# Router logits of the last three groups taken from turned x1 with a centred, scaled router, in a fused adaLN, gated attention and mixture-of-experts block

### What is the reference?

```python
x = x + ga * attention(layernorm(x) * (1 + ca) + sa)      # x1
h = layernorm(x) * (1 + cb) + sb                          # h2
logits = h @ Wg + bg
probs = softmax(logits)
gate_vals, exp_idx = top_k(probs, 2)
gate_vals = gate_vals / sum(gate_vals)
eidx = exp_idx.T.reshape(-1)
oh = one_hot(eidx, 8)
pos = sum((cumsum(oh, axis=0) - oh) * oh, axis=-1)
keep = pos < capacity
...
h = gelu(einsum('ecd,edf->ecf', buf, W1) + b1)            # buf: the rows gathered for each expert
ye = einsum('ecf,efd->ecd', h, W2) + b2
out = x + gb * sum of the two experts' rows, each times its gate
```

### What does the change do?

For groups 13, 14 and 15 TensorE turns x1 itself, without waiting for its normalisation, and multiplies it by a router that has been scaled by 1 + cb and centred over the 256 features; VectorE multiplies the result by the group's rstd and adds a constant row (sb times the router, plus the bias). The centred router is made once by TensorE and ScalarE, in place of TensorE's filler matmuls (`spin_attention`). GpSimd makes h2 of all groups. The position matmuls move to another PSUM bank, and 12 of those of the first part now stand behind the last logits. The gates of all tiles are made on VectorE with a reciprocal, between the first `ohlo` pieces, and leave in one DMA, where GpSimd made them in two parts with pow and two DMAs. The split of the first half of W1, and part of the ranking of the first part, stand earlier on ScalarE and VectorE. VectorE waits for the row stores later.

```diff
+        MBT = sb("MBT", [P, 2, KD, P], F32, ramp)
+        cmat = sb("cmat", [P, 2, P], F32, ramp)
+        wcb = sb("wcb", [P, KD, E], F32, ramp)
+        wc = sb("wc", [P, KD, E], F32, ramp)
+        c3 = sb("c3", [P, E], F32, ramp)
...
-        LAST_H2 = GROUPS - 2
+        SHORT = GROUPS - 3
+        LASTB = B - 1
+        assert SHORT // GPB == LASTB
...
-            for part, ts in enumerate(GATE_PARTS):
-                sp.wait_ge(s_gates, 3 * part + 3)
-                sp.dma_start(rows_t[:, ts, 2 * D:], gates[:, ts, :]).then_inc(s_gateout, 16)
+            sp.wait_ge(s_gates, 3)
+            sp.dma_start(rows_t[:, :, 2 * D:], gates[:]).then_inc(s_gateout, 16)
...
+                root = rs_last[:] if (kind, g) == ("h", GROUPS - 1) else rs[g % 2][:, k]
+                pool.tensor_tensor(root, ve[g % 2][:, k], neghalf[:, k], ALU.pow).then_inc(s_root, 1)
+
+            def centring_blocks():
+
+                pool.wait_ge(s_modps, 3)
+                pool.tensor_scalar(cmat[:, 0, :], ident[:], -1.0 / D, None, ALU.add).then_inc(s_cmat, 1)
+                pool.memset(cmat[:, 1, :], -1.0 / D).then_inc(s_cmat, 1)
...
+            def last_h2_normed(g):
+
+                q = g % 2
+                root = rs_last if g == GROUPS - 1 else rs[q][:, KIND["h"]]
+                pool.wait_ge(s_root, g - GROUPS + 4)
+                for t in range(TG):
+                    pool.tensor_scalar(xn2[q][:, t, :], x1[q][:, t, :], mv[q][:, KIND["h"], t, 0:1], root[:, t:t + 1],
+                                       ALU.subtract, ALU.mult).then_inc(s_xn2, 1)
...
-            def gate_pairs(part):
-
-                ts = GATE_PARTS[part]
-                pool.wait_ge(s_exp, part + 1)
-                pool.tensor_scalar(rm["se"][:, ts], rm["ex"][:, ts], 1.0, None, ALU.add).then_inc(s_gates, 1)
-                pool.wait_ge(s_gates, 3 * part + 1)
-                pool.tensor_tensor(gates[:, ts, 0], rm["se"][:, ts], minus1[:, ts], ALU.pow).then_inc(s_gates, 1)
-                pool.wait_ge(s_gates, 3 * part + 2)
-                pool.tensor_tensor(gates[:, ts, 1], rm["ex"][:, ts], gates[:, ts, 0], ALU.mult).then_inc(s_gates, 1)
-
-            for part in range(2):
-                gate_pairs(part)
+            for g in range(SHORT + 1, GROUPS):
+                last_h2_normed(g)
+                h2_scaled(g)
+                h2_shifted(g)
...
             pool.wait_ge(s_zero, 16)
-            pool.wait_ge(s_gateout, 16 * 2)
+            pool.wait_ge(s_gateout, 16)
...
+            def router_scaled():
+
+                act.wait_ge(s_mbt, 1)
+                act.wait_ge(s_modps, 3)
+                act.wait_ge(s_small, 16 * 5)
+                act.activation(MBT[:].rearrange("p j k n -> p (j k n)"), psum[:, BX, :], ACT.Copy).then_inc(s_mbts, 1)
+                act.wait_ge(s_mbts, 1)
+                for k in range(KD):
+                    act.activation(wcb[:, k, :], rw[:, k, :], ACT.Identity, scale=MBT[:, 0, k, 0:1]).then_inc(s_wcb, 1)
+
+            def router_centred():
+
+                act.wait_ge(s_wcps, 1)
+                act.activation(wc[:].rearrange("p k e -> p (k e)"), psum[:, BX, 64:64 + KD * E], ACT.Copy).then_inc(s_wc, 1)
+
+            def gate_exp():
+
+                act.wait_ge(s_dl, 1)
+                act.activation(rm["ex"][:], rm["dl"][:], ACT.Exp).then_inc(s_exp, 1)
...
                 if has(s + 1):
                     h_rows(s + 1)
                 if s == GROUPS - 1:
+                    first_w1_hi(0)
                     gate_of(s)
...
             h2_turned(GROUPS - 4)
+            router_scaled()
             y_affine(GROUPS - 1)
             last_z_hi()
-            for i in range(KD):
-                first_w1_hi(i)
             h2_turned(GROUPS - 3)
+            router_centred()
             h2_turned(GROUPS - 2)
             h2_turned(GROUPS - 1)
+            act.activation(warm[:], ident[:, 0:1], ACT.Exp).then_inc(s_warm, 1)
 
             act.wait_ge(s_rc, 12)
             act.activation(iob[:, 0:P, :], io[:].unsqueeze(2).broadcast_to([P, P, PAIR]), ACT.Copy).then_inc(s_iob, 1)
             act.activation(iob[:, P:, :], io[:, 0:NC].unsqueeze(2).broadcast_to([P, NC, PAIR]), ACT.Copy, bias=float(P))\
                 .then_inc(s_iob, 1)
-            for part, ts in enumerate(GATE_PARTS):
-                act.wait_ge(s_dl, part + 1)
-                act.activation(rm["ex"][:, ts], rm["dl"][:, ts], ACT.Exp).then_inc(s_exp, 1)
+            first_w1_hi(1)
+            gate_exp()
             for i in range(2):
                 first_w2_hi(i)
 
+            act.wait_ge(s_warm, 1)
...
+            def turn_x1(g):
+
+                pe.wait_ge(s_x1, g + 1)
+                if g > SHORT:
+                    pe.wait_ge(s_h2Ts, g)
+                turn(turned_at(g), x1[g % 2], g % 2).then_inc(s_h2T, 1)
+
+            def turn_mod_rows():
+
+                pe.wait_ge(s_mb, 16)
+                for j, row in enumerate((2, 1)):
+                    for k in range(KD):
+                        n = j * KD + k
+                        last = pe.transpose(psum[:, BX, n * P:(n + 1) * P], MB[:, LASTB, row, k * P:(k + 1) * P], ident[:])
+                last.then_inc(s_mbt, 1)
+
+            def centre_router():
+
+                pe.wait_ge(s_cmat, 2)
+                pe.wait_ge(s_wcb, KD)
+                for m in range(KD):
+                    for k in range(KD):
+                        pe.matmul(psum[:, BX, 64 + m * E:64 + (m + 1) * E], cmat[:, int(k != m), :], wcb[:, k, :],
+                                  start=(k == 0), stop=(k == KD - 1))
+                for k in range(KD):
+                    mm = pe.matmul(psum[:, BX, 80:80 + E], MBT[:, 1, k, :], rw[:, k, :], start=(k == 0),
+                                   stop=(k == KD - 1))
+                mm.then_inc(s_wcps, 1)
+
             def logits(g):
 
+                w = rw if g < SHORT else wc
                 pe.wait_ge(s_h2Ts, g + 1)
+                if g == SHORT - 1:
+                    pe.wait_ge(s_mbts, 1)
+                if g == SHORT:
+                    pe.wait_ge(s_wc, 1)
+                if g == GROUPS - 2:
+                    pe.wait_ge(s_yn, TG * GROUPS)
                 for t in range(TG):
                     for k in range(KD):
                         mm = pe.matmul(logits_at(g)[:, t * E:(t + 1) * E], h2T[g % 2][:, k, t * P:(t + 1) * P],
-                                       rw[:, k, :], start=(k == 0), stop=(k == KD - 1))
+                                       w[:, k, :], start=(k == 0), stop=(k == KD - 1))
                 mm.then_inc(s_lg, 1)
...
-            def spin_attention(n, b):
-
-                for _ in range(n):
-                    pe.matmul(psum[:, b, :], whi[:, 0, 0, 0:P], whi[:, 0].rearrange("p k d -> p (k d)"), start=True,
-                              stop=True)
...
                     outputs_of(s - 1)
 
-            pe.wait_ge(s_h32, KD * GROUPS)
-            spin_attention(7, BX)
-            turn_yn(GROUPS - 1)
-            spin_attention(1, BX)
-            outputs_of(GROUPS - 2)
...
-            last_outputs()
-            logits(GROUPS - 4)
-            turn_h2(GROUPS - 3)
-            pe.wait_ge(s_x1, GROUPS - 1)
-            pe.wait_ge(s_yn, TG * GROUPS)
+            pe.wait_ge(s_h32, KD * GROUPS)
+            turn_mod_rows()
+            turn_x1(SHORT)
+            pe.wait_ge(s_y, GROUPS)
             pe.wait_ge(s_rc, 12)
             pe.wait_ge(s_ohd, 1)
-            pe.matmul(psum[:, BY, :].rearrange("p (j e) -> p j e", e=E), onesb[:],
+            pe.matmul(psum[:, BP, :].rearrange("p (j e) -> p j e", e=E), onesb[:],
                       none[:].unsqueeze(1).broadcast_to([P, J, E]), start=True, stop=False)
             ahead_in_tile(0, 0)
-            positions(0, range(0, 3))
-            logits(GROUPS - 3)
-            positions(0, range(3, 10))
-            turn_h2(GROUPS - 2)
-            positions(0, range(10, 13))
+            positions(0, range(0, 5))
+            turn_yn(GROUPS - 1)
+            positions(0, range(5, 6))
+            outputs_of(GROUPS - 2)
+            logits(SHORT - 1)
+            centre_router()
+            last_outputs()
+            turn_x1(GROUPS - 2)
+            logits(SHORT)
+            turn_x1(GROUPS - 1)
             logits(GROUPS - 2)
-            turn_h2(GROUPS - 1)
-            positions(0, range(13, 16))
             logits(GROUPS - 1)
-            positions(0, range(16, TA))
+            positions(0, range(6, TA))
 
             pe.wait_ge(s_ohd, 2)
...
+                if g == SHORT + 2:
+                    v.wait_ge(s_h2T, SHORT + 1)
                 v.tensor_tensor(x1[q][:], X[:, TG * g:TG * g + TG, :], bank(BO if g < GROUPS - 1 else BG), ALU.add)\
                     .then_inc(s_x1, 1)
+
+            def router_constant():
+
+                v.wait_ge(s_wcps, 1)
+                v.wait_ge(s_wc, 1)
+                v.tensor_tensor(c3[:], psum[:, BX, 80:80 + E], rb[:], ALU.add).then_inc(s_c3, 1)
+
+            def short_logits_in(g):
+
```

(156 more changed lines are left out.)

### Where does the old version spend its time?

The page is one execution under the profiler, slowest core; times in us unless marked ns, Lnnn a source line. Parts: engine busy times, 40 slices in busy tenths (PEclk is TensorE's granted clock), DMA queues, the critical chain, the costliest instruction groups (busy, mean ns, idle before and its releaser), DMA issues.

```text
span 600.6 us, 12096 instructions
## 1 busy us (share of the span) xinstructions
PE 576.9 (96%) x4320; PEld 547.6 (91%) x4321; DVE 449.8 (75%) x1053; ACT 264.0 (44%) x478; POOL 337.4 (56%) x357
## 2 busy tenths in 40 slices
PE   8989999999889999999999999999999999999993
PEld 7788899999769999899899999999989989998993
DVE  3698888898788968787766797777688865687643
ACT  4666766776440624444241371334253433144300
POOL 3558887787546634466535756445657464442333
PEclk9999999999997999999999999999999999999998
DMA  7366752343324927545634845744764662332223
GB/s 245 109 182 183 234 194 76 103 158 106 110 52 124 300 36 192 116 81 134 152 60 80 233 91 100 204 89 79 166 163 88 152 166 32 66 72 28 27 29 36
DMA packets 55035, 72.79 MB, mean 121 GB/s; under 512 B 9132, under 2 KB 46132, under 8 KB 54840
## 3 DMA queue, kind: packets, MB, share of 16 engines
q0 software_dynamic: 17488, 31.16, 26.6%
q1 hardware_dynamic: 36376, 39.16, 20.7%
q10 hardware_dynamic: 1104, 1.58, 0.8%
HBM read 47.84 MB, written 24.04 MB: 120 GB/s over the span
## 4 chain that ended last, share of the span: by engine, by line
PE 66%; DVE 7%; issue 2%; POOL 2%; ACT 1%; DVEq 0%; ACTq 0%; POOLq 0%
PE psum L339 20%; PE psum L341 20%; PE psum L340 20%; PE psum L1182 3%; DVE glo L1786 2%; PE psum L1148 1%; DVE W1lo L1769 1%; DVE ghi L1784 1%; PE psum L942 1%; PE psum L1108 1%; PE psum L1001 1%; DVE ohlo L1659 1%; DVE yu L1754 1%; ACT hThi L865 0%; POOL xn L582 0%
## 5 line engine op out<-in xcount | busy, mean ns | idle before, releaser
L665 POOL DMA_INDIRECT out<-yb,sidx x77 | 122.1, 1586 | 172.6 <-DVE yb L1758 140.7
L874 ACT ACTIVATE g<-psum,b1c 128x512 f32<-128x512 f32 (+2 forms) x168 | 102.1, 612 | 127.4 <-PE psum L341 123.7
L339 PE MATMUL psum<-W2hi,ghi 128*128 128x256 f32 (+1 forms) x536 | 151.9, 283 | 0.7 <-DVE yu L1754 0.7
L341 PE MATMUL psum<-W2hi,glo 128*128 128x256 f32 (+1 forms) x536 | 151.5, 283 | 0.0
L340 PE MATMUL psum<-W2lo,ghi 128*128 128x256 f32 (+1 forms) x536 | 151.1, 282 | 0.0
L339 PE MATMUL psum<-hThi,W1hi 128*128 128x384 f32 (+3 forms) x344 | 120.1, 349 | 0.3 <-issue 0.2
L341 PE MATMUL psum<-hThi,W1lo 128*128 128x384 f32 (+3 forms) x344 | 117.8, 342 | 0.0
L340 PE MATMUL psum<-hTlo,W1hi 128*128 128x384 f32 (+3 forms) x344 | 117.7, 342 | 0.0
L650 POOL DMA_INDIRECT xg<-token_rows,gidx x80 | 92.8, 1160 | 29.6 <-issue 29.0
L1786 DVE TENSOR_TENSOR glo<-g,ghi 128x512 fp32r<-128x512 f32 (+2 forms) x168 | 100.6, 599 | 5.8
L339 PEld LDWEIGHTS psum<-W2hi,ghi 128*128 128x128 f32 (+1 forms) x536 | 101.0, 188 | 1.5 <-DVE yu L1754 1.3
(11 more groups left out here) (190 smaller groups left out, 976.3 us busy)
## 6 DMA issues: line engine op xcount, KB each, us to landing
W1raw<-w SPq DMA_DIRECT2D x8, 1024.0 KB, 5.9
W2raw<-w SPq DMA_DIRECT2D x8, 1024.0 KB, 6.0
X<-x SPq DMA_DIRECT2D x16, 256.0 KB, 3.1
out<-x SPq DMA_DIRECT2D x16, 256.0 KB, 2.3
token_rows<-GB SPq DMA_DIRECT2D x16, 256.0 KB, 3.3
token_rows<-h SPq DMA_DIRECT2D x16, 256.0 KB, 2.5
out<-zeros SPq DMA_DIRECT2D x1, 1280.0 KB, 5.7
xg<-token_rows,gidx POOLq DMA_INDIRECT x80, 4.2
```

The source lines that it names most:

```text
L339: eng.matmul(dst, lh, rh, start=(i == 0), stop=False)
L341: mm = eng.matmul(dst, ll, rh, start=False, stop=(i == n - 1))
L665: pool.indirect_dma_start(out=out, out_offset=bass.IndirectOffsetOnAxis(ap=sidx[:, e, t:t + 1].bitcast(U32), axis=0), in_=yb[:, t, :], in_ ...
L874: act.activation(g32[m % NG][:, 0:n], psum[:, m % 4, 0:n], ACT.Gelu_apprx_tanh, bias=b1c[:, e, m:m + 1]).then_inc(s_gelu, 1)
```

### How long did it take before?

| | before |
|---|---|
| median of 3 runs | 602.84 us (602.45 to 603.18) |
| profiled execution, its own time | 602.34 us |
| span of the profiled execution | 600.6 us |
| TensorE busy | 576.9 us (96%) |
| VectorE busy | 449.8 us (75%) |
| ScalarE busy | 264.0 us (44%) |
| GpSimd busy | 337.4 us (56%) |
| mean granted TensorE clock | 0.991 |

### What happened to the run time?

The kernel now needs 1.2% more time.

| | before | after |
|---|---|---|
| median | 602.94 us (602.45 to 603.18, 4 runs) | 610.52 us (609.08 to 611.91, 4 runs) |
| ratio | | 1.0124, 95% interval 1.011 to 1.0138: 1.2% slower, clear of the noise |
| span of the profiled execution | 600.6 us | 607.3 us |
| mean granted TensorE clock | 0.991 | 0.982 |

What follows compares the result with a forecast made beforehand. Bound by one chain from the last group's x1 through logits, positions and index table to the first gather, then full TensorE: -5 (logits) +1.6 (positions) +0.4 (gates) +3.5 (store) = +0.5, giving 603.2 us, range 600.6 to 605.6.

Steps and rivals of the forecast that it cites:

- the last logits come about 5 us earlier: End of the logits chain: normalisation leaves the path between x1 and the turn; last LG at 164.1 instead of 169.0 us.
- the twelve position matmuls behind the last logits give 1.6 us back: Logits to positions: twelve matmuls instead of two, 0.2 us each; posb moves from 173.5 to about 170.1 us.
- the gates are ready 6.9 us behind them: VectorE after posb: gates stand behind the third one-hot piece, ready at 177.0 us, no earlier than 177.3 before.
- a 32 KB store takes 5 to 6.4 us: Gates store before the first gather: one 32 KB store takes 5 to 6.4 us, landing at 182 to 183.5.
- the gather therefore starts 0 to 1.5 us later than before: First gather, at 183.0 us before: waiting for the gates store, it starts between 0 and 1.5 us later.
- TensorE, idle before the first rows, may run the first expert products at half clock: Experts' products: the clock 0.50 stretch after idling may slide into them, costing up to 2.7 us.
- forecast +0.4: Positions to index table: gate work between the one-hots adds 0.4 us.
- forecast +3.5: Index table to first gather: waiting for the gates store adds 3.5 us to the sum.
- The strongest other side: First gather: large store lands as fast as small ones, gather 2 to 3 us sooner, 600.2 us; faster had 0.28.

### Why was the prediction wrong?

The main cause of the loss of 7.6 us (602.94 to 610.52 us) is that the gates became the last thing the first gather waits for. They stand behind three one-hot pieces on VectorE and leave in one 32 KB store, which was issued at 179.5 us and landed 6.9 us later, at 186.3, while the index table was ready at 181.1. With the gates made and stored ahead of the positions, and all else of the change kept, the kernel took 603.13 us. With only the gates moved to VectorE and into one late store in the kernel before, and nothing else of the change, it took 610.19 us, 1.25% more than before, where the whole change costs 1.24%. In its profile 1.5 us of this stood beside a fall of TensorE's clock, which the profile of the whole change has not, so the near equality is partly luck, but some 6 us are the gates' own by that estimate. The two together show the cause.

The prediction forecast 603.2 us, no change, in a range of 600.6 to 605.6. Its steps:

- That the last logits come about 5 us earlier, at 164.1 us: they came at 164.5. Right.
- That the twelve position matmuls behind the last logits give 1.6 us back, with the position products at 170.1 us: they stood at 170.5 us. Right. (VectorE, slower than before in the same stretch, was ready for them only at 170.4 as well.)
- That the gates are ready 6.9 us behind them, at 177.0: mis-sized. They took 9.0 us, until 179.4. VectorE's work ran beside h2 on GpSimd until 176.4 us and was slower. From the timeline of the kernel before (`oheq` and `ohlo` are one-hots of the positions):

```profile
175.63 0.49 DVE L1653 TENSOR_TENSOR oheq<-iob,col 128x640 f16<-128x640 f16 x1
176.04 1.22 DVE L1659 TENSOR_TENSOR ohlo<-iob,lof 128x2048 f16<-128x2048 f16 x1
```

and of the changed kernel, with GpSimd's three steps of h2 of the last group (`POOL`):

```profile
169.83 2.45 POOL L597 TENSOR_SCALAR xn<-x,mv,rs_last 128x256 f32<-128x256 f32 x2
...
171.91 0.23 DVE L1740 SCALAR_TENSOR_TENSOR colb<-posi,e 128x64 f32<-128x64 int32 x1
...
172.36 1.49 POOL L615 TENSOR_TENSOR xn<-xn,MB 128x256 f32<-128x256 f32 x2
...
173.17 1.02 DVE L1750 TENSOR_TENSOR oheq<-iob,col 128x640 f16<-128x640 f16 x1
...
174.01 2.42 POOL L625 TENSOR_TENSOR h<-xn,MB 128x256 f32<-128x256 f32 x2 [0.17 <-POOL xn L615]
...
174.12 1.74 DVE L1756 TENSOR_TENSOR ohlo<-iob,lof 128x2048 f16<-128x2048 f16 x1
175.78 0.70 DVE L1618 TENSOR_SCALAR rm_se<-rm_ex 128x32 f32<-128x32 f32 x1
176.39 0.48 DVE L1763 TENSOR_TENSOR ohv<-oheq,tokv 128x640 f16<-128x640 f16 x1
```

  With h2 of the last two groups cut to 8 columns, `oheq` and `ohlo` were back at 0.49 and 1.22 us, and the stretch took 6.8 us, so the forecast's 6.9 us fits a VectorE that works undisturbed. The Trainium skill, page GPSIMD Engine Reference, section Specifications, says that GpSimd's SBUF interfaces are shared with VectorE and contend where VectorE has two SBUF inputs (or uses a two-port mode). The trace agrees for `oheq` and `ohlo`, which have two. But the slow rows above all lie beside GpSimd's second and third step; beside the first, `colb`, which also has two SBUF inputs, kept its 0.23 us. The slow `rm_se` has one SBUF input, and whether it ran in such a mode no row shows.
- That a 32 KB store takes 5 to 6.4 us: it took 6.9 us, 0.5 us over the upper bound. Two stores of 18 and 14 KB had taken 4.6 and 4.1 us; the slope between them, 0.125 us for each KB, gives 6.35 us, and the prediction also allowed less, down to 5 us. The Trainium skill, page DMA: Bandwidth & Descriptors, section Bandwidth, calls transfers under 64 KB dominated by their descriptors, beside figures for loads into SBUF. The trace agrees for these stores: 256 KB of h2 rows landed in 2.5 us in the same profile, 32 KB of gates in pieces of 8 bytes in 6.9 us.
- That the gather therefore starts 0 to 1.5 us later than before: it started 4.6 us later. This is the step that failed. Its mechanism, the wait for the gates store, was named and right; its size was too small, as the errors of the two steps above add up on it: 2.4 us for the gates and 0.5 to 1.9 us for the store.
- That TensorE, idle before the first rows, may run the first expert products at half clock, up to 2.7 us: it did. After 4.52 us without work the granted clock was 0.57 from 192 to 200 us. The first twelve expert products and the four transposes behind them took 3.2 us (196.70 to 199.92), against 1.9 us before (191.40 to 193.25), and the difference grew from 5.3 us at the first expert product to 6.7 us of span, 1.4 us more. But the sum left this term out and gave it only to the range, though its own steps made the idling likely.

The terms as the two profiles have them, each the growth of one stretch: the logits 4.5 us earlier (forecast 5), +1.5 from them to the positions (+1.6), +2.5 from there to the index table (one-hots beside GpSimd, and the gate steps; forecast +0.4), +5.1 from the table to the gather (the store; forecast +3.5), +0.7 from the gather to the first product and +1.4 behind it (neither was in the sum): +6.7 us. The remaining 0.9 us of the medians is between executions. The index table and the first expert product of the kernel before:

```profile
181.68 0.17 DVE L1683 TENSOR_SCALAR gidx<-psum 128x10 int32<-128x10 f32 x1 [0.52 <-PE psum L1157]
...
191.40 0.35 PE L339 MATMUL psum<-hThi,W1hi 128*128 128x256 f32 x1
```

The stated range was also narrower than its own terms: a gather 1.5 us later and 2.7 us for the clock would already have given 607.0 us, above its end of 605.6.

The strongest other side, a store as fast as the small ones and a gather 2 to 3 us sooner, did not come: even when cut in two, the last part took 6.5 us.

What is not settled: how much the short route to the logits is worth once the gates are out of the way. With early gates alone the logits were still 3.7 us earlier than in the kernel before (165.3 us), but the index table came 0.35 us later (182.0): the gate steps stood ahead of the positions, and from the positions to the table VectorE, beside GpSimd, took 10.0 us instead of 8.2. With early gates and h2 cut to 8 columns, three of ten runs took 599.4 to 599.7 us, about 3 us under the kernel before, and the others 601.6 to 604.4; the median of 602.75 us shows no gain.

### What carries over to other kernels?

When a chain is shortened, list everything that the next shared step waits for, with the time at which each lands, before anything is moved behind it: here a side product of the routing, not its main one, became the last arrival, and 4.5 us of earlier logits bought nothing. A small store in pieces of a few bytes can take longer than a large one in long pieces, so its producer belongs as early as its data allow. A part of it sent ahead, as the kernel before did, may be worth more than one tidy store at the end; this was not tried by itself. And when a wait in front of a busy TensorE grows, put the clock that it loses into the sum and not only into the range.

### What did the runs show of the hardware that was not expected?

- Stores of the gates, from SBUF to DRAM in pieces of 8 bytes: 14 KB 4.1 us, 18 KB 4.4 to 4.6 us, 32 KB 6.5 to 7.4 us, and 18 KB followed at once by 14 KB 6.5 us for the second.
- Stores issued behind the gates store took long. With early gates and h2 cut to 8 columns, the last 256 KB store of h2 rows, issued 2.6 us behind the gates store, took 6.6 us, against 2.8 us in the changed kernel, where it left ahead of the gates.
- A one-input VectorE operation on 128 x 32 elements took 0.70 us beside the last of GpSimd's three steps of h2, and 0.18 us with h2 cut to 8 columns.
- TensorE's granted clock fell to half in the middle of the routing in some executions and not in others. In the kernel with h2 cut to 8 columns and in the one with the split store it averaged 0.66 from 159.4 to 164.4 us, straight after a stretch in which TensorE was busy 9.40 of 9.40 us; in the profile of the changed kernel, after the same kind of stretch, it stayed at 1.00:

```profile
150.00:159.40 9.40, 9.40 (x77) 8.46 (x78) 8.36 (x22) 6.58 (x14) 5.76 (x10) 1.00 0.09 31
159.40:164.40 5.00, 5.00 (x45) 4.95 (x45) 3.42 (x17) 2.39 (x4) 3.85 (x6) 1.00 0.68 237
```

  So no idle time of TensorE stood in the 9.4 us ahead of the fall. What brought it down is open. In those two profiles the positions stood 3.2 and 3.6 us later, and the fall may be behind much of the spread of the changed kernel (609.1 to 611.9 us, where all runs of the kernel before lay between 601.7 and 603.5); that is not shown.
